# Bias matmuls of a transformer layer over 128 rows in place of 3

### What does this kernel compute?

```python
# 2 x 2048 tokens, width 256, 16 heads of 16, window 128, 8 experts, top 2
h = emb_table[x] + pe                                  # float32
a = layernorm(h)
qkv = a @ Wqkv + bqkv                                  # (256, 768): bias of 768
o = windowed_softmax_attention(qkv)                    # blocks of 128, keys within 128
h = h + o @ Wout + bout                                # bias of 256
g = layernorm(h)
gate = softmax(g @ Wg + bg)                            # bias of 8
w, e = top_k(gate, 2); w = w / (sum(w) + 1e-8)
h = h + sum over experts of w_e * (gelu(g @ W1[e] + b1[e]) @ W2[e] + b2[e])
```

### What does the change do?

The tiles of bias parts and of ones cover all 128 partitions. GpSimd clears the tile of parts at the start, VectorE then writes the three parts into rows 0 to 2 after a new semaphore, and the copy kept for attention takes all 128 rows. The matmuls' text is unchanged; through the tiles' shapes they contract over 128 rows, of which 125 add zero.

```diff
--- before.py
+++ after.py
@@ -106,8 +106,8 @@
         b1_col = keep("b1_col", [P, E * FC], F32)
         wo16 = keep("wo16", [P, DC, 2, D], F16)
         wg16 = keep("wg16", [P, DC, 2, E], F16)
-        bias3 = keep("bias3", [3, D + E], BF16)
-        ones3 = keep("ones3", [3, P], BF16)
+        bias3 = keep("bias3", [P, D + E], BF16)
+        ones3 = keep("ones3", [P, P], BF16)
         ident16 = keep("ident16", [P, P], F16)
         ident32 = keep("ident32", [P, P], F32)
         before = keep("before", [P, P], BF16)
@@ -333,9 +333,9 @@
         wg_in = carve(DC, E, dt=F32)
         brow = carve(OB_2, dt=F32)[0:3, :]
         bs3 = carve(OB_2, dt=BF16)[0:3, :]
-        all_bias3 = carve(OB_2, dt=BF16)[0:3, :]
+        all_bias3 = carve(OB_2, dt=BF16)
         sel = carve(4, dt=F32)[0:3, 0:3]
-        ones_g = carve(GT, dt=BF16)[0:3, :]
+        ones_g = carve(GT, dt=BF16)
         a_stat = carve(GROUP, 6, dt=F32)
         a_mv = carve(GROUP, 2, dt=F32)
         a_rstd = carve(GROUP, 2, dt=F32)
@@ -367,6 +367,7 @@
 
             return range(g, g + 1) if g < GROUPS - 2 else range(g, GROUPS) if g == GROUPS - 2 else ()
 
+        s_bias_zero = sem("bias_rows_zeroed")
         s_idx_in, s_small, s_bias_in = sem("indices_loaded"), sem("small_loaded"), sem("bias_loaded")
         s_bias_step, s_bias = sem("bias_step"), sem("bias_split")
         s_const, s_cleared, s_pad = sem("constants_made"), sem("cleared"), sem("padding_stored")
@@ -655,6 +656,7 @@
             g_.memset(ident16[:], 0.0).then_inc(s_cleared, 1)
             g_.memset(ident32[:], 0.0).then_inc(s_cleared, 1)
             g_.memset(k.before[:], 0.0).then_inc(s_cleared, 1)
+            g_.memset(all_bias3, 0.0).then_inc(s_bias_zero, 1)
             pool.wait_ge(s_idx_in, 16)
             for u in range(GROUP):
                 gather(0, u)
@@ -987,7 +989,8 @@
             v_.memset(v_t[:, :, :, DH:VW], 1.0 / XS).then_inc(s_ones_v, 1)
             v_.memset(member[:].rearrange("p m t e -> p (m t e)"), 0.0).then_inc(s_po, 1)
             dve.wait_ge(s_bias_in, 2 * 16)
-            split_bias(dve, v_, brow, bs3, all_bias3, PS, sel, s_bias_step, s_bias)
+            dve.wait_ge(s_bias_zero, 1)
+            split_bias(dve, v_, brow, bs3, all_bias3[0:3, :], PS, sel, s_bias_step, s_bias)
             dve.wait_ge(s_bias, 1)
             v_.tensor_copy(bias3[:], all_bias3[:, OB_OUT:OB_2]).then_inc(s_bias, 1)
             for u in range(GROUP):
```

### What did one profiled run look like?

The page is one execution under the profiler, slowest core; times in us unless marked ns, Lnnn a source line. Parts: engine busy times, 40 slices in busy tenths (PEclk is TensorE's granted clock), DMA queues, the critical chain, the costliest instruction groups (busy, mean ns, idle before and its releaser), DMA issues. The chain is left out here.

```text
span 1038.0 us, 29227 instructions
## 1 busy us (share of the span) xinstructions
PE 878.0 (85%) x9549; PEld 639.0 (62%) x9550; DVE 713.2 (69%) x2266; ACT 556.2 (54%) x1097; POOL 566.8 (55%) x633
## 2 busy tenths in 40 slices
PE   1989979999898899998983059999999999998884
PEld 0444425565556555655652048889889899886773
DVE  7788568888887988888854448845455455465663
ACT  2555426777677677777773056634343343345553
POOL 6683104555666566666675234656656566553332
PEclk9999789999999999999996569999999999999998
DMA  5899922222433333333111257753323223255661
GB/s 163 257 297 289 257 72 64 74 75 74 74 74 79 79 73 75 75 74 74 44 38 31 81 175 208 185 130 47 54 42 50 51 45 50 43 128 179 183 200 21
DMA packets 109595, 111.24 MB, mean 107 GB/s; under 512 B 22570, under 2 KB 101674, under 8 KB 107405
## 3 DMA queue, kind: packets, MB, share of 16 engines
q1 hardware_dynamic: 92062, 86.22, 29.5%
q0 software_dynamic: 17408, 23.41, 12.3%
HBM read 58.40 MB, written 35.59 MB: 91 GB/s over the span
## 5 line engine op out<-in xcount | busy, mean ns | idle before, releaser
L838 DVE CUSTOM_DVE_ANT_0 junk<-psum,masks 128x384 bf16<-128x384 f32 (+1 forms) x512 | 259.5, 537 | 60.6 <-PE psum L1194 52.8
L745 ACT ACTIVATE probs<-psum 128x768 f32<-128x768 f32 (+1 forms) x256 | 200.6, 784 | 94.9 <-PE psum L1212 92.5
L1553 POOL DMA_INDIRECT out<-y,dst_row x71 | 135.9, 1914 | 181.1 <-DVE y L1638 101.5
L1743 PE MATMUL psum<-w,h 128*128 x1704 | 194.9, 274 | 5.1 <-issue 4.0
L1194 PE MATMUL psum<-ks,qz 112*128 112x384 f16 (+2 forms) x576 | 167.1, 312 | 22.7 <-DVE mx L838 19.7
L1743 PEld LDWEIGHTS psum<-w,h 128*128 128x128 f16 x1704 | 164.9, 98 | 27.1 <-issue 7.6
L1592 ACT ACTIVATE gel<-psum,b_col 128x256 f32<-128x256 f32 x224 | 92.5, 473 | 151.9 <-PE psum L1729 151.8
L1729 PE MATMUL psum<-xT_e,w 128*128 128x256 f16 x1344 | 153.3, 275 | 2.9 <-issue 1.6
L616 POOL TENSOR_SCALAR_AFFINE_SELECT probs<-probs 128x512 f32<-128x512 f32 x120 | 76.7, 639 | 126.3 <-ACT probs L745 125.8
L1729 PEld LDWEIGHTS psum<-xT_e,w 128*128 x1344 | 132.2, 99 | 19.6 <-issue 3.4
L1212 PE MATMUL psum<-qz,ks 113*128 113x256 f16 x736 | 123.3, 274 | 0.0
(11 more groups left out here) (183 smaller groups left out, 1278.7 us busy)
## 6 DMA issues: line engine op xcount, KB each, us to landing
ks<-w SPq DMA_DIRECT2D x15, 1024.0 KB, 4.8
ks<-w SPq DMA_DIRECT2D x24, 512.0 KB, 5.5
v_rows<-w SPq DMA_DIRECT2D x8, 544.0 KB, 5.0
vs<-v_rows SPq DMA_DIRECT2D x16, 272.0 KB, 5.4
w<-pe_tab SPq DMA_DIRECT2D x8, 512.0 KB, 5.5
h_rows<-w SPq DMA_DIRECT2D x8, 512.0 KB, 3.3
w<-w SPq DMA_DIRECT2D x8, 512.0 KB, 6.8
q_stack<-w SPq DMA_DIRECT2D x16, 256.0 KB, 4.9
```

Source lines behind the costliest of these rows:

```text
L745: a_.activation(probs[:, p % 4, 0:n, :, :].rearrange("p j a t -> p (j a t)"), flat_pt(p)[:, 0:n * TWO], ACT.Exp, scale=SCALE).then_inc(s_e ...
L838: v_.tensor_tensor_reduce(out=junk[:, s % 2, 0:width], in0=psum[:, s % 2, 0:width], in1=masks[:, at:at + width], scale=1.0, scalar=-3.0e38 ...
L1553: nc.gpsimd.indirect_dma_start(k.out, bass.IndirectOffsetOnAxis(dst_row[:, u, h:h + 1], 0), y[:, u % 2, h, :], None, compute_op=ALU.add).t ...
L1743: last = nc.tensor.matmul(ps, h16[:, r, hl, f, h * P:(h + 1) * P], k.w2_16[:, bass.ds(e * (FC * 2 * D) + (f * 2 + wl) * D, D)], start=(f = ...
```

### How long did it take before?

| | |
|---|---|
| median of 3 runs | 1037.37 us (1032.47 to 1038.13) |
| profiled execution | 1039.76 us, its span 1038.0 us |
| PE busy | 878.0 us (85%) |
| DVE, ACT, POOL busy | 713.2, 556.2, 566.8 us |
| mean granted TensorE clock | 0.955 |
| projections, L1308 and L1319 | 50.3 us and 29.7 us, 192 matmuls each |
| bias matmuls, L1305 (3 x 512) | 12.9 us, 32 of 404 ns |
| bias matmuls, L1316 (3 x 256) | 9.5 us, 32 of 295 ns |
| bias matmuls, L1249 (3 x 256 and 3 x 8) | 9.0 us and 5.6 us, 32 each |

### What was expected?

Tensor work was taken to bound the kernel where the change acts, with DMA close behind in the first stage and VectorE in attention. 1037.4 - 5 (first stage) - 3 (attention) = about 1029.5 us, range 1018 to 1037.

### What happened to the run time?

Change in run time: -0.77%.

The kernel took 1028.37 us (median of 20 runs, 1024.43 to 1035.33) against 1036.34 us before (20 runs, 1031.74 to 1042.23): ratio 0.9923, 95% interval 0.9908 to 0.9939, so 8 us or 0.8% faster. Timed once more later, in the fifth experiment, the same code gave 0.9943 (0.9923 to 0.9963), 5.9 us.

What follows compares the result with a forecast made beforehand.

Steps and rivals of the forecast that it cites:

- That the join, not the matmul, costs: Bias matmuls keep their length; about 0.1 us is lost on each side, 0.2 us saved per bias matmul on 128 rows.
- That type is no reason: Bias matmul joins: bf16 type does not cause the gaps, since four bf16 loads on 128 rows overlap, 0.17 us in all.
- Attention, 3 us forecast: 64 bias matmuls in attention: 12.8 us at most, perhaps 3 us arrive, as most start after PE waited for ScalarE's copy.
- First stage, 5 us forecast: 64 bias matmuls in the first stage: 12.8 us at most, of which perhaps 5 us reach the end.
- the DMA share of 0.95: First stage: DMA close behind PE at share 0.95 leaves 5% of the stage's some 100 us, limiting the gain.
- The clock, feared as the way to slower: Quicker PE waits on DMA, loses its clock once more, about 4 us; with gathers 1 us later, gaps open: 1042 us; slower 0.06.

Runs made afterwards that it cites:

- the fifth experiment: The changed kernel, same code with all 128 bias matmuls on 128 rows, timed again beside the kernel before: 1031.33 us against 1037.24, ratio 0.9943.

### Why was the prediction right?

**The main cause.** The bias matmuls cost the same time themselves on 3 and on 128 rows (295 ns for 256 columns either way). What the change removed are bare weight loads (loads that run under no matmul) of about 0.1 us each, one on either side of a bias matmul in the first stage and one behind it in attention: a matmul on 3 rows was followed by its 128-row neighbour after 0.21 us, on 128 rows after 0.11 us, and the six matmuls ahead of the next bias matmul took 0.76 us and then 0.66. PE's busy time fell by 15.6 us, and 8.0 us of the run (1036.34 to 1028.37 us, 20 runs each), or 5.9 us in a second timing (1037.24 to 1031.33), were gained. With tiles and zeroing of the change but three-row matmuls, the joins were open again and the time was 0.9984 of before (0.9962 to 1.0006): the rows are the cause, not the start or the layout. The forecast of 1029.5 us had this mechanism. That the total came out as well, 8 us forecast and 8.0 or 5.9 measured, is in part luck: its term for the first stage, 5 us, was over twice what is seen there, and the stages' marks account for some 5 of the 8.0 us.

**That the join, not the matmul, costs: right.** It was read off starts, not durations. Durations of neighbours overlap and showed nothing: 401 ns for a 128-row matmul of 512 columns, 404 ns for a 3-row one. A kernel with 96, 64, 33 and 32 rows made the rule of it sharper: 96 rows join like 128, while 64, 33 and 32 join like 3. The score matmuls on 112 rows join their neighbours without a gap as well: in the profile after the change two of them start at 121.03 us and the 128-row bias matmul behind them at 121.25, two steps of 0.11. So it is not a matter of very few rows: the bound lies above 64 and at or below 96. Nothing between the two was tried.

The Trainium skill, "TensorE: Matmul & The Clock Gate", under "LDWEIGHTS (loading the stationary operand)", says that a 32 x 128 weight load takes the same time as a 128 x 128 one. The trace agrees nearly: medians of 90 to 91 ns for a load on 3 rows, 95 to 98 ns on 128. The same page of the Trainium skill, under "The mechanism" of its part on packing, says that a load is pulled ahead of running matmuls when its row groups do not conflict or when it goes to the background weight buffer. The runs fit the second way for neighbours that both have 96 rows or more, whose loads ran under the matmul before; that it fails between a matmul of 64 rows or fewer and one of 128 is what these runs add. Which circuit is behind it they cannot show.

**That type is no reason: right.** The loads of 128-row bf16 matmuls overlapped before, and after the change the bf16 bias matmuls stand between f16 ones with both joins closed.

**Attention, 3 us forecast: right.** The weight loads of 62 of its 64 bias matmuls wait for ScalarE's copy, so nothing could hide them and only the join behind them could close: 0.07 us for the gate, 0.09 us for the output projection, 32 of each, 5 us of PE time. From the first to the last sum of values, kernels with fewer than 128 rows in attention's bias took 396.2 to 397.2 us (five profiles), kernels with 128 rows 393.1 to 394.1 us (three profiles): the means differ by 3.2 us. With attention alone changed the kernel took 1034.16 us, ratio 0.996 (0.9932 to 0.9987), 3.7 us below before. Part of the rest is seen as a longer wait ahead of the value matmuls, mostly for GpSimd's masked probabilities: 4.4 us before, 5.3 us after.

**First stage, 5 us forecast: too much, and DMA is only a part of the reason.** With this stage alone on 128 rows the kernel took 1035.63 us, ratio 0.9975 (0.9954 to 0.9997), 2.3 us below before and only 0.6 us below the kernel with the zeroing alone. For like time at 1.2 GHz the stretch from the first score to the first sum of values shrank by 1.5 to 2.1 us. The forecast let 5 of 12.8 us through and named the DMA share of 0.95 as the limit; the trace shows where the groups' gain went. Before the fourth group VectorE starts to normalise at 57.7 us in both kernels, because GpSimd, at work since 47.9 us with pauses of 0.3 us at most, inverts the deviations only then; PE started the third group's last six matmuls at 55.05 us in place of 56.73 and waited 3.67 us in place of 1.95. At the seventh group PE was 1.0 us ahead at 95.5 us and 0.2 us at 103.8 us, as it waited 3.96 us in place of 2.59 for ScalarE's copies, which came behind a wait of 3.79 us (before 3.64) for a DMA store of queries. A DMA store is also what GpSimd had waited for until 47.9 us, 4.6 us in both kernels. So DMA lies on these chains, with GpSimd, VectorE and ScalarE in between; that less DMA would let more through was not tried. The last group began 0.9 us earlier (111.47 against 112.38 us), and the first score matmuls lie at 117.5 to 119.9 us in no order of the rows. What counts is the end of the stage, where PE has ten bias matmuls on the path, 2.0 us. With only the last group's eight on 128 rows the kernel took 1035.14 us, 0.5 us from the one with all 64; the intervals (0.9956 to 1.0002 and 0.9954 to 0.9997) allow this reading but do not prove it.

**The clock, feared as the way to slower: it moved profiles, not the comparison.** In the pair of profiles from before and after, the first sum of values came 5.2 us earlier, more than the joins can give. Granted clock from 117 to 131 us was 0.63 before and 0.88 after, as a spell at 1.2 GHz lasted 10.2 us in the one and 3.4 us in the other. Such spells differed between kernels of the same rows too: 0.63, 0.76 and 0.88 with three rows, 0.76 and 0.88 with 128. Only about 2 of the 5.2 us are the joins' work; whoever took all of it for that would have called the forecast's 5 us confirmed. The mean granted clock over the whole span was 0.955 before and 0.953 after.

**What stays open.** 3.2 us in attention and 1.5 to 2.1 us at the end of the first stage are some 5 us, against 5.9 and 8.0 us measured; the intervals of the two timings overlap (0.9908 to 0.9939, 0.9923 to 0.9963). Part of the difference between the two first profiles, 2.8 us, lies in the experts' stage (from its first transposes to its last matmul 417.6 us before, 414.8 us after), whose code is untouched. There the last slots wait on gathered rows. It was 415.0 us when the change was run again, but also 414.3 us in a kernel with bias matmuls on 32 to 96 rows and 416.9 to 418.4 us in the other four kernels, so the width of the bias does not order it. Whether that stage gains from arriving earlier was not tried.

### What carries over to other kernels?

When a small matmul (a bias, a rank-one term) stands in a chain of full ones, read the start of each matmul and not its duration, and compare with the step of its neighbours. If 0.1 us is missing on both sides, pad the small one with zero rows to 96 or 128: the matmul costs nothing more, and the zeroing is one memset in idle time (0.97 us here). Count the gain only where TensorE sets the pace: of 15.6 us of PE time some 6 to 8 us arrived. And compare stage marks of two single profiles only where they spent like time at the lower clock.

### What did the runs show of the hardware that was not expected?

- Weight loads of 128-row matmuls hide behind a matmul on 96 or 112 rows but not behind one on 64, 33 or 3: from start to start 0.21 us for 64 rows and 256 columns, where 128 rows gave 0.11, and 0.22 us for 96 rows and 512 columns, where 3 rows gave 0.32.
- The spell at 1.2 GHz near 118 us lasted 3.4, 6.8 or 10.2 us in profiles of three kernels with the same first-stage matmuls, and in all eight profiles it was one of these three lengths. PE had run nothing for 2.3 to 3.8 us before its first score matmul (at 117.5 to 119.9 us), and the spell began within 0.9 us of that matmul. With the spells the stretch from there to the first sum of values varied by up to 3.5 us.
